# A graph kernel: the projection of node rows moved from the counting stage into the sort, and counting one-hots with the edges innermost

**Profile.** The page is one execution under the profiler, slowest core; times in us unless marked ns, Lnnn a source line. Parts: engine busy times, 40 slices in busy tenths (PEclk is TensorE's granted clock), DMA queues, the critical chain, the costliest instruction groups (busy, mean ns, idle before and its releaser), DMA issues. The chain is left out here.

```text
span 8127.5 us, 189912 instructions
## 1 busy us (share of the span) xinstructions
PE 6545.1 (81%) x41984; PEld 4810.6 (59%) x41985; DVE 5869.3 (72%) x21098; ACT 4240.9 (52%) x12397; POOL 4980.8 (61%) x4940
## 2 busy tenths in 40 slices
PE   7857777776774999999999999984788888888884
PEld 3445555555553877777777777773444444444443
DVE  9957777777775888888888888877455555555557
ACT  2223333333332666666656665651577777777773
POOL 0047777777775656566656665650477777777771
PEclk9966666666666999999999999995788888888887
DMA  3330000000001655555655555572311111111112
GB/s 96 110 137 19 19 19 19 19 19 19 19 19 49 168 162 163 159 166 164 166 157 161 163 165 162 162 150 68 11 14 14 14 14 14 14 14 14 14 14 65
DMA packets 653241, 633.15 MB, mean 78 GB/s; under 512 B 186600, under 2 KB 568143, under 8 KB 653008
## 3 DMA queue, kind: packets, MB, share of 16 engines
q0 software_dynamic: 211328, 358.86, 18.7%
q1 hardware_dynamic: 413456, 246.43, 11.2%
q10 hardware_dynamic: 28224, 25.70, 0.9%
HBM read 540.28 MB, written 90.16 MB: 78 GB/s over the span
## 5 line engine op out<-in xcount | busy, mean ns | idle before, releaser
L799 POOL DMA_INDIRECT attend_kv<-kv_dram,attend_rec x1680 | 1737.6, 1034 | 1192.3 <-PE attend_sum_ps L1082 687.4
L1448 POOL DMA_INDIRECT diffuse_far<-stalks_dram,diffuse_rec x1680 | 1671.6, 995 | 803.2 <-issue 510.4
L591 POOL DMA_INDIRECT records_dram<-sort_rec,sort_row x1564 | 1568.0, 1003 | 524.2 <-issue 487.2
L1561 PE MATMUL diffuse_flow_ps<-diffuse_placed,diffuse_dst_hot 128*128 128x392 f32 x3360 | 1661.7, 611 | 216.0 <-DVE diffuse_placed L1524 215.4
L1082 PE MATMUL attend_sum_ps<-attend_kv,attend_hot 128*128 128x272 f32 x3360 | 1144.2, 427 | 109.6 <-DVE attend_kv L932 94.3
L577 ACT ACTIVATE sort_table<-sort_table_ps 128x98 f32<-128x98 f32 x1568 | 396.6, 253 | 1457.5 <-PE sort_table_ps L558 1398.3
L547 PE MATMUL sort_other_ps<-all_ident,sort_src_f 128*128 128x128 f32 x1568 | 668.3, 426 | 589.5 <-DVE sort_junk_r L506 580.3
L561 PE MATMUL sort_first_ps<-sort_table,sort_hot_pT 128*128 128x98 f32 x3136 | 1045.6, 433 | 0.0
L1524 DVE SCALAR_TENSOR_TENSOR diffuse_placed<-all_row,diffuse_of,diffuse_differs 128x392 f32<-128x392 f32 x1680 | 1010.3, 623 | 0.4 <-PE diffuse_flow_ps L1561 0.3
L953 DVE TENSOR_TENSOR all_sums<-all_sums,attend_sum_ps 128x272 f32 x1680 | 727.6, 433 | 263.5 <-PE attend_sum_ps L1082 236.5
L561 PEld LDWEIGHTS sort_first_ps<-sort_table,sort_hot_pT 128*128 128x128 f32 x3136 | 792.7, 310 | 85.0 <-ACT sort_hot_pT L579 0.3
(11 more groups left out here) (237 smaller groups left out, 14363.7 us busy)
## 6 DMA issues: line engine op xcount, KB each, us to landing
attend_q<-queries_dram SPq DMA_DIRECT2D x1680, 64.0 KB
attend_kv<-kv_dram,attend_rec POOLq DMA_INDIRECT x1680
diffuse_far<-stalks_dram,diffuse_rec POOLq DMA_INDIRECT x1680
records_dram<-project_blank SPq DMA_DIRECT2D x30, 868.0 KB, 22.1
attend_rec<-records_dram SPq DMA_DIRECT2D x210, 124.0 KB
diffuse_rec<-records_dram SPq DMA_DIRECT2D x210, 124.0 KB
records_dram<-sort_rec,sort_row POOLq DMA_INDIRECT x1564
kv_dram<-project_kv ACTq DMA_DIRECT2D x98, 192.0 KB, 2.2
```

Of the source, the lines that this page charges most:

```text
L591: nc.gpsimd.indirect_dma_start(rec_dram[:, :], bass.IndirectOffsetOnAxis(ap=row[0:parts, h, j:j + 1], axis=0), rec[0:parts, h, j], None).t ...
L799: nc.gpsimd.indirect_dma_start(kv[:, turn.slot, t, 0:DH + DIM], None, kv_dram[:, :], bass.IndirectOffsetOnAxis(ap=rec[:, turn.slot, t, DST ...
L1448: nc.gpsimd.indirect_dma_start(far[:, turn.slot, t], None, stalks_dram[:, :], bass.IndirectOffsetOnAxis(ap=rec[:, turn.slot, t, DST:DST + ...
L1561: nc.tensor.matmul(flow_ps[:, :, :], dst_hot[:, turn.slot, t], placed[:, t], start=False, stop=False).then_inc(tile_into, 1)
```

**Old kernel.**

- time before, median of 3 runs: 8101.79 us (8097.73 to 8103.48)
- the profiled execution: its time, its span: 8129.19 us, 8127.5 us
- busy: PE, DVE, ACT, POOL: 81%, 72%, 52%, 61%
- granted TensorE clock, mean: 0.827
- DMA: 633.15 MB, mean 78 GB/s

**Computes.**

```python
qkv = x @ Wqkv + bqkv                       # (12500, 512), every node row projected once
q, k, v = qkv[:, :128], qkv[:, 128:256], qkv[:, 256:]
s, t = src, dst
qe = q[s] * SCALE + edge_attr @ Wq_rpe + bq_rpe
ke = k[t] + edge_attr @ Wk_rpe + bk_rpe
attn = segment_softmax(einsum("ehd,ehd->eh", qe, ke), s)
out = segment_sum(v[t] * attn, s)           # then layernorm(x + out), the second layer, layernorm
```

**Patch.** The x loads, transposes, products, copies and stores of the projection leave the counting stage. In the sort, chunk i of edges carries block i of node rows: its transposes stand at tile 1 of the chunk, its products at tiles 4 to 6 and 8 to 10, its copies at tiles 3 and 12, its stores at tile 14, all with one buffer and one PSUM bank; the 512 columns are projected in two halves of 256. The weights, the bias rows and the ones now live until the sort's end. In the counting stage the one-hots change their order in memory from (edge, node) to (node, edge): a repeated row of node numbers, `row_rep`, is built once, and TensorE reads each one-hot with a step of 16 elements.

```diff
-    hot_p = k.sb("hot_p", [P, 2, CT, P], BF16)
-    hot_b = k.sb("hot_b", [P, 2, CT, NB], BF16)
+    row_rep = k.sb("row_rep", [P, P, CT], BF16)
+    hot_p = k.sb("hot_p", [P, 2, P, CT], BF16)
+    hot_b = k.sb("hot_b", [P, 2, NB, CT], BF16)
...
         (count_edges, sync)
-            load(0, 0, 0)
-            load(1, 1, 0)
-            with sp.Fori(1, NB // 2 - 1) as i:
-                for h in range(2):
-                    load(2 * i + h, h, i)
-            load(NB - 2, 0, NB // 2 - 1)
-            load(NB - 1, 1, NB // 2 - 1, NLAST)
             for n in range(BLANKS):
...
         (count_edges, vector)
+            nc.vector.tensor_copy(row_rep[:, :, :], spread(c["row_bf"][:, :], CT)).then_inc(index_step, 1)
...
-                    nc.vector.tensor_tensor(hot_p[:, h], over(c["row_bf"][:, :], CT),
-                                            spread(at_bf[:, bass.ds(g * CT, CT)], P), ALU.is_equal).then_inc(hot_ready, 1)
+                    nc.vector.tensor_tensor(hot_p[:, h], row_rep[:, :, :],
+                                            over(at_bf[:, bass.ds(g * CT, CT)], P), ALU.is_equal).then_inc(hot_ready, 1)
...
         (count_edges, tensor)
-                        last = nc.tensor.matmul(count_ps[:, :], hot_p[:, h, j], hot_b[:, h, j], start=False, stop=False)
+                        last = nc.tensor.matmul(count_ps[:, :], hot_p[:, h, :, j], hot_b[:, h, :, j], start=False, stop=False)
...
         (sort_and_project, sync)
+            def load_x(i, rows=P):
+                need(sp, x_turned, i)
+                sp.dma_start(xs[0:rows, :], x[bass.ds(i * P, rows), :]).then_inc(x_in, 16)
...
         (sort_and_project, tensor)
+            def turn_x(i):
+                pe.wait_ge(x_in, 16 * i + 16)
+                need(pe, q_copied, i)
+                need(pe, kv_copied, i)
+                for a in range(2):
+                    last = nc.tensor.transpose(qkv_ps[:, a * P:(a + 1) * P], xs[:, a * P:(a + 1) * P], c["ident"][:, :])
+                last.then_inc(x_turned, 1)
+
+            def project(i, z, part):
+                cols = slice(z * DIM, (z + 1) * DIM)
+                if z == 0 and part == 0:
+                    pe.wait_ge(xT_copied, i + 1)
+                if part < 2:
+                    nc.tensor.matmul(qkv_ps[:, cols], xT[:, part * P:(part + 1) * P], w[:, part, cols], start=(part == 0), stop=False)
+                else:
+                    last = nc.tensor.matmul(qkv_ps[:, cols], ones_bf[:, :], bias_rows[:, cols], start=False, stop=True)
+                    if z == 1:
+                        last.then_inc(projected, 1)
...
+                        if h == 0 and j == 1:
+                            turn_x(i)
+                        elif h == 0 and j in (4, 5, 6):
+                            project(i, 0, j - 4)
+                        elif h == 1 and j in (0, 1, 2):
+                            project(i, 1, j)
...
         (sort_and_project, scalar)
+            def copy_x(i):
+                act.wait_ge(x_turned, i + 1)
+                nc.scalar.activation(xT[:, :], qkv_ps[:, 0:DIM], ACT.Copy).then_inc(xT_copied, 1)
+
+            def copy_rows(i):
+                act.wait_ge(projected, i + 1)
+                need(act, rows_out, 32 * i)
+                nc.scalar.activation(q[:, :], qkv_ps[:, 0:DH], ACT.Copy, scale=SCALE).then_inc(q_copied, 1)
+                nc.scalar.activation(kv[:, :], qkv_ps[:, DH:], ACT.Copy).then_inc(kv_copied, 1)
...
+                        if h == 0 and j == 3:
+                            copy_x(i)
+                        elif h == 1 and j == 4:
+                            copy_rows(i)
+                        elif h == 1 and j == 6:
+                            send_rows(i)
```

More of the change, by code:

```diff
@@ L129, in over, with count_edges @@
     return ap.unsqueeze(1).to_broadcast([p, n, a])
-def project_and_count(nc, k, c, x, src, dst, Wqkv, bqkv, e, q_dram, kv_dram, rec_dram, counts):
-    w = k.sb("w", [P, 2, DH * 2 + DIM])
+def count_edges(nc, k, c, src, dst, Wqkv, bqkv, w, bias_rows, ones_bf, e, rec_dram, counts):
     bias = k.sb("bias", [1, DH * 2 + DIM])
@@ L138, in project_and_count @@
     bias_parts = k.sb("bias_parts", [1, 3, DH * 2 + DIM], BF16)
[L139 to L144, removed]
     blank = k.sb("blank", [P, BLANK, REC])
@@ L149, in project_and_count @@
     of_bf = k.sb("of_bf", [P, NCH * CT], BF16)
-    hot_p = k.sb("hot_p", [P, 2, CT, P], BF16)
-    hot_b = k.sb("hot_b", [P, 2, CT, NB], BF16)
-    xT_ps = [k.ps(f"xT_ps{h}", [P, DIM]) for h in range(2)]
-    qkv_ps = [k.ps(f"qkv_ps{h}", [P, DH * 2 + DIM]) for h in range(2)]
+    row_rep = k.sb("row_rep", [P, P, CT], BF16)
+    hot_p = k.sb("hot_p", [P, 2, P, CT], BF16)
+    hot_b = k.sb("hot_b", [P, 2, NB, CT], BF16)
     count_ps = k.ps("count_ps", [P, NB])
@@ L159, in project_and_count @@
     edges_in = k.sem("edges_in")
[L160 to L166, removed]
     blanks_out = k.sem("blanks_out")
@@ L199, in _ @@
                 sp.dma_start(bias_rows[n:n + 1, :], bias_parts[:, n]).then_inc(bias_placed, 16)
-            def load(b, h, i, rows=P):
-                need(sp, transposed, 2 * i + h - 1)
-                sp.dma_start(xs[0:rows, h, :], x[bass.ds(b * P, rows), :]).then_inc(x_in[h], 16)
-            load(0, 0, 0)
-            load(1, 1, 0)
-            with sp.Fori(1, NB // 2 - 1) as i:
-                for h in range(2):
-                    load(2 * i + h, h, i)
-            load(NB - 2, 0, NB // 2 - 1)
-            load(NB - 1, 1, NB // 2 - 1, NLAST)
             for n in range(BLANKS):
@@ L217, in _ @@
             sp.wait_ge(edges_in, 64)
+            sp.wait_ge(weights_in, 32)
+            sp.wait_ge(bias_placed, 48)
         @block.vector
@@ L234, in _ @@
             nc.vector.tensor_scalar(scratch2[:, :], flat, 7, None, ALU.arith_shift_right).then_inc(index_step, 1)
-            dve.wait_ge(index_step, 3)
+            dve.wait_ge(index_step, 4)
             nc.vector.tensor_copy(at_bf[:, :], scratch[:, :]).then_inc(index_step, 1)
@@ L239, in _ @@
             nc.vector.tensor_copy(e["of"][:, :], scratch2[:, :])
-            dve.wait_ge(index_step, 5)
+            dve.wait_ge(index_step, 6)
             def body(i):
@@ L246, in body @@
                     need(dve, counted, g - 1)
-                    nc.vector.tensor_tensor(hot_p[:, h], over(c["row_bf"][:, :], CT),
-                                            spread(at_bf[:, bass.ds(g * CT, CT)], P), ALU.is_equal).then_inc(hot_ready, 1)
-                    nc.vector.tensor_tensor(hot_b[:, h], over(c["row_bf"][:, 0:NB], CT),
-                                            spread(of_bf[:, bass.ds(g * CT, CT)], NB), ALU.is_equal).then_inc(hot_ready, 1)
+                    nc.vector.tensor_tensor(hot_p[:, h], row_rep[:, :, :],
+                                            over(at_bf[:, bass.ds(g * CT, CT)], P), ALU.is_equal).then_inc(hot_ready, 1)
+                    nc.vector.tensor_tensor(hot_b[:, h], row_rep[:, 0:NB, :],
+                                            over(of_bf[:, bass.ds(g * CT, CT)], NB), ALU.is_equal).then_inc(hot_ready, 1)
             rounds(dve, NCH // 2, body)
@@ L254, in _, with body @@
         def _(pe):
-            pe.wait_ge(weights_in, 32)
-            pe.wait_ge(bias_placed, 48)
             nc.tensor.matmul(count_ps[:, :], c["zeros_bf"][:, :], c["zeros_bf"][:, 0:NB], start=True, stop=False)
[L259 to L268, removed]
+            def body(i):
                 for h in range(2):
                     g = 2 * i + h
-                    if not (last_round and h == 1):
-                        turn(g + 1, 1 - h, i + h)
                     pe.wait_ge(hot_ready, 2 * g + 2)
                     for j in range(CT):
-                        last = nc.tensor.matmul(count_ps[:, :], hot_p[:, h, j], hot_b[:, h, j], start=False, stop=False)
+                        last = nc.tensor.matmul(count_ps[:, :], hot_p[:, h, :, j], hot_b[:, h, :, j], start=False, stop=False)
                     last.then_inc(counted, 1)
[L277 to L283, removed]
+            rounds(pe, NCH // 2, body)
             nc.tensor.matmul(count_ps[:, :], c["zeros_bf"][:, :], c["zeros_bf"][:, 0:NB], start=False, stop=True).then_inc(all_counted, 1)
@@ L287, in _ @@
         def _(act):
[L288 to L309, removed]
             act.wait_ge(all_counted, 1)
             nc.scalar.activation(counts[:, :], count_ps[:, :], ACT.Copy).then_inc(all_counted, 1)
-            for h in range(2):
-                act.wait_ge(rows_out[h], 32 * (NB // 2))
             act.wait_ge(all_counted, 2)
@@ L376, in _, with sort_and_project @@
             sp.wait_ge(blocks_out, 16)
-def sort_edges(nc, k, c, e, edge_attr, base, rec_dram):
+def sort_and_project(nc, k, c, e, edge_attr, base, rec_dram, x, w, bias_rows, ones_bf, q_dram, kv_dram):
     attr = k.sb("attr", [P, 2, G, RPE])
@@ L406, in sort_edges @@
     table_ps = k.ps("table_ps", [P, NB])
+    xs = k.sb("x", [P, DIM])
+    xT = k.sb("xT", [P, DIM])
+    q = k.sb("q", [P, DH])
```

(30 more changed lines are left out.)

**Predicted.** VectorE's one-hots were taken to set the counting stage and GpSimd's scatters to pace the sort. The terms summed to 8102 - 184 - 50 + 20 = 7888 us, stated as 7900 for possibly slower strided reads; range 7855 to 8020 us.

**Outcome.** The edit saved 2.4% of the run time.

The changed kernel takes 7903.7 us (median of 4 runs, 7899.2 to 7907.6) where the kernel before takes 8100.2 us: the ratio is 0.9757, with a 95% interval of 0.974 to 0.9774. The profiled execution took 7906.3 us, its span is 7904.6 us.

What follows compares the result with a forecast made beforehand.

Steps and rivals of the forecast that it cites:

- VectorE's one-hots become about half as dear: Counting stage: with two 16-bit elements per cycle the one-hots cost 1222 and 973 ns instead of 2285 and 1787, saving 184 us.
- The tail of blank records goes: End of counting: blank records, about 50 us in which nothing else runs, start early and hide, saving 50 us.
- so even a doubling costs nothing: Counting stage: TensorE's count products, 56 ns each, stay hidden up to 137 ns despite reads with a 32-byte stride.
- GpSimd's scatters pace the sort and hide the projection: Sort: VectorE waited 5.1 us per chunk for GpSimd; the projection's products, 3.2 us at clock 0.62, fit in that.
- that it costs 20 us: Sort: transposes, bias and copies nearly fill the rest of the wait, so 20 us are allowed for the projection.
- the 3.2 forecast: Sort: the projection's products take 3.2 us per chunk at the sort's clock of 0.62, 2.0 us at counting's clock.
- The sum: Whole kernel: 8102 - 184 - 50 + 20 = 7888 us, stated as 7900 us.
- the chance of slow reads: Counting stage: some chance that strided reads are slower, for which the sum of 7888 us was stated as 7900.

**Why the prediction held, and which of its steps failed.**

The main cause of the 196 us is the counting stage: the first scatter of the sort starts at 349 us instead of 499 us. Two things make up these 149 us, and the second needs the first. Moving the projection out takes away the 50 us after the last one-hot in which only the blank records were written (the writes that clear the sorted records beforehand), and it frees TensorE; with the move alone the first scatter came 56 us earlier, and the kernel took 8018 us, 82 us less than before. The one-hots turned to have the edges innermost then cost VectorE about half, and the first scatter comes another 93 us earlier. But with them alone, and the projection left in the counting stage, the kernel took 8377 us, 277 us more than before: TensorE then carries dear count products and the projection, the latter at a lower clock, and needs 6.8 us per chunk of edges (98 chunks in all) where VectorE used to need 3.87.

Step by step:

- **VectorE's one-hots become about half as dear (forecast 1222 and 973 ns): right.** They took 1226 and 968 ns, instead of 2285 and 1787. The Trainium skill (VectorE: DVE Perf Modes, "What auto-detection actually checks") says that an operation with two sources packs two elements per cycle where all tensors are 16-bit with a step of one; the trace agrees, and it did so with only 2 elements innermost too (1216 ns).
- **The tail of blank records goes (forecast 50 us): right.** With the projection moved and the one-hots left as they were, the counting kept VectorE's pace, and the first scatter came 56 us earlier.
- **TensorE reads its count operands with a step of 32 bytes, and this stays hidden behind VectorE, "so even a doubling costs nothing": failed.** The sum put the reads at nothing, and room was left for little more than a doubling; a count product more than tripled, from 56 to 184 ns, over the 137 ns that VectorE's new pace leaves. TensorE now sets the stage at 2.95 us per chunk and VectorE waits about 0.8 us of it. With a step of 4 bytes instead of 32, and VectorE's one-hots as fast (1216 and 965 ns), the kernel took 7820 us: the step cost 83 us. A lower clock is not the reason: 16 products at a step of 4 bytes took 1.49 us at a granted clock of 0.50, while 16 at a step of 32 bytes, beside the projection, took 2.93 us at 0.93. It is the streamed operand that costs: with only that one strided, products mostly started 179 ns apart; with only the loaded one strided, 16 products took 1.52 us, about as much as with both dense (1.49). The Trainium skill (SBUF — State Buffer, "Door 1: The DMA port swizzle") says that an access to a new line of 16 bytes pays a penalty, so that steps of up to 8 bf16 elements are free; the trace agrees for the stream (81 ns from product to product at 4 bytes as at dense, 179 to 184 ns at 32 bytes), and the 1.52 against 1.49 us show no such price for the load.
- **GpSimd's scatters pace the sort and hide the projection: right; that it costs 20 us: wrong.** VectorE still waits for GpSimd (343.7 us in 162 groups of 8 tiles). The projection's products took 243.8 us in 1700 us, about 3.0 us per chunk, near the 3.2 forecast; that is luck in part, as the forecast took the clock of the old sort, 0.62, and it rose to 0.78, where the same scaling would give 2.5 us, an estimate. Instead of 20 us more the sort took 28 us less, because the mean scatter fell from 1003 to 985 ns, 1564 times, with the same idle time between scatters (524.2 us). The projection's place brings it about: the five kernels with it in the sort show 2034 to 2037 us there, the three profiles without it 2061 to 2063. By what means it shortens the scatters stays open.
- **The sum.** The forecast had the stages ahead of the sort shorter by 234 us and the sort longer by 20; measured were 149 shorter and 28 shorter. An error of 85 us on one side met one of 48 us on the other and about 20 us in the attention, which the forecast did not touch, and 12 us had been added for the chance of slow reads. That the forecast of 7900 us lies so near the measured 7903.7 us is luck: the terms missed by far more than their sum.

Of the 196 us, counting (149) and sort (28) leave about 20. They lie in the attention, which took 2853 and 2880 us in two profiles of the kernel before, and 2838 us with the change; over all eight profiles the granted clock there lay between 0.96 (the 2880 us) and 0.98 (the 2838 us). What part of them the change brings about stays open.

**What to carry to other kernels.**

When a layout is turned for the engine that sets the pace, price the other reader of the same tile before anything else: VectorE's gain of 1.9 us per chunk came with 2 us of dearer reads on TensorE, and the two edges innermost that serve both were worth another 83 us. Moving work out of a stage can be worth less than half by itself (82 of 196 us) and still be what makes a second change pay, which alone cost 277 us; run the parts apart before either is credited. A stage that one engine paces, as GpSimd's scatters pace the sort, is a place to hide the work of the others.

**What the runs showed of the hardware.**

- Streaming 98 bf16 columns through TensorE took 179 to 184 ns at a step of 32 bytes, and 81 ns at 4 bytes or dense in the same surroundings. Loading the other operand at 32 bytes cost next to nothing (16 products in 1.52 us instead of 1.49).
- 16 dense count products took 0.90 us in the kernel before, where the projection kept TensorE busy in between, and 1.49 us with the projection gone, where it idles 2.4 us per chunk, although the granted clock reads 1.00 in both (first line: before; the others: the move alone). With two edges innermost the same bursts took 0.91 us at 1.00 and 1.49 us at 0.50. So the move alone's bursts have the length of the lower level, and its reading of 1.00 does not fit them; the same reading of 1.00 in the counting stage of the changed kernel is to be taken with the same care.

```profile
407.04 0.90 PE L275 MATMUL project_count_ps<-project_hot_b,project_hot_p 128*128 128x98 bf16 x16 [0.54 <-DVE project_hot_b L249]
```

```profile
411.07 1.49 PE L236 MATMUL count_count_ps<-count_hot_b,count_hot_p 128*128 128x98 bf16 x16 [2.42 <-DVE count_hot_b L223]
```

```profile
100.00:400.00 300.00, 113.97 (x1228) 97.50 (x1227) 300.00 (x155) 0.00 (x0) 0.00 (x0) 1.00 0.00 0
```

- The scatters have a median of 958 ns and a tail up to 1.48 us. In the kernel before 207 of 1564 took over 1.1 us, 93% of them beside VectorE's one-hot of 392 elements, as here, against 14% of the shorter ones; with the change 117 did, and the median stayed (959 ns), so the sort's 28 us lie in these long ones. That VectorE's instruction makes them long was not tested.

```profile
1510.82 1.13 POOL L591 DMA_INDIRECT records_dram<-sort_rec,sort_row  x1 [0.30 <-issue]
```

```profile
1510.56 0.56 DVE L462 TENSOR_TENSOR sort_hot_b<-sorting_row_bf,sort_of_bf 128x392 bf16<-128x392 bf16 x1
```
